# A state-space and FFN chain on eight cores: the first item in halves, sequence 1's parts an item sooner, and its row steps, copies and weight scalings in another order

### What does this kernel compute?

```python
def layer(x):                                   # x: (16, 256, 128) float32
    # 1. selective state space, 128 channels x 32 states
    dt = softplus(x @ dt_w.T + dt_b)
    A  = -exp(log_A)
    b, c = x @ B_w.T + B_b, x @ C_w.T + C_b
    for t in range(256):
        h = exp(A * dt[t]) * h + (dt[t] * x[t]) * b[t]
        y[t] = sum_n(h * c[t]) + D_skip * x[t]
    x = layernorm(x + y)
    # 2. Fourier-domain product along the channels, then layernorm
    x = layernorm(x + real(ifft(fft(x) @ (w_freq_real + 1j * w_freq_imag))) + bias)
    # 3. RWKV time mix: key, value, gate; two decayed sums over time
    xx = shift_by_one(x)
    k, v, r = (mix(x, xx, m) @ W.T for each of key, value, gate)
    kc = exp(min(k, 60)); out = sigmoid(r) * decayed(kc * v) / (decayed(kc) + 1e-8)
    x = layernorm(x + out @ Wo.T)
    # 4. gated FFN, width 352; inputs and weights rounded to FP4 in blocks of 16
    h = silu(q(x) @ q(w_gate).T) * (q(x) @ q(w_up).T)
    return layernorm(x + q(h) @ q(w_down).T)
```

### What was edited?

Item 0 is spread, decayed, driven and scanned in two halves of 256 columns, in banks of their own; the remainder of `u` is taken between the halves. The by-part selectors are copied by GpSimd instead of VectorE. Sequence 1's `positive`, `dt`, `u`, parts and remainders each come one item sooner. The quotient of the FFN weights comes behind read 0 instead of read 2, the steps of their rounding are placed anew, and the scaling back is in three pieces, the first (384 of 1120 columns) in item 29. Behind the items `fourier_rows(1)` comes ahead of the half inverse, `squares2(1)` ahead of `up_weights`, `down_weights` behind `x2_rows(2)`, and 4 warming products take the place of 8. In the FFN the third chunk of the transposed hidden rows has a semaphore of its own, and in the last tile the copy of the first two chunks waits for these two alone.

```diff
-W_GRIDS = {7: 0, 8: 1, 13: 2, 15: 3}
-W_SUMS = {14: 0, 16: 1, 17: 2, 18: 3}
-W_DIFFS = {19: 0, 24: 1, 26: 2, 28: 3}
+W_GRIDS = {4: 0, 7: 1, 8: 2, 13: 3}
+W_SUMS = {12: 0, 14: 1, 16: 2, 18: 3}
+W_DIFFS = {19: 0, 23: 1, 25: 2, 27: 3}
+W_SCALED = (0, WGU // 2, WGU, WQN)
+W_BACK = 29
+DT_HALF, U_HALF = Y_BANK
@@ GpSimd, before its copy of sel
+            pool.wait_ge(s_second, 16)
+            for j in range((NM - NF) // 2):
+                nc.gpsimd.tensor_copy(selp[:, j, :, :, :], ident...).then_inc(selp_g, 1)
@@ GpSimd, in the loop over the items, behind read(i)
-                if i == 2:
+                if i == 0:
                     pool.wait_ge(w_steps, 3)
                     nc.gpsimd.tensor_tensor(blocks(wn[:, :]), blocks(wq[:, :]), spread(wri[:, :]), ALU.mult).then_inc(w_pool, 1)
-                if i == 5:
+                if i == 4:
                     second_dt_u()
-                if i == 7:
+                if i == 6:
                     second_rest()
-                if i == 9:
+                if i == 8:
                     lowest(1)
+                if i == W_BACK:
+                    back_on_scales(*W_SCALED[0:2])
...
-            back_on_scales(0, WGU)
-            back_on_scales(WGU, WQN)
+            back_on_scales(*W_SCALED[1:3])
+            back_on_scales(*W_SCALED[2:4])
             rsqrt(0, 1, sq1, rs1)
@@ ScalarE
+            def decay_first():
+                g0, g1 = ITEMS[0][0]
+                act.wait_ge(half_dt, 1)
+                nc.scalar.activation(av[0][:, 1:SEQ], bank[DT_BANK[0]][:, 1:SEQ], ACT.Exp,
+                                     scale=asc[:, g0:g0 + 1]).then_inc(half_decay, 1)
+                act.wait_ge(dt_sp, 1)
+                nc.scalar.activation(av[0][:, SEQ + 1:T], bank[DT_HALF][:, 1:SEQ], ACT.Exp,
+                                     scale=asc[:, g1:g1 + 1]).then_inc(decay_ok, 1)
...
-                if i == 9:
+                if i == 8:
                     split_high(1)
-                if i == 11:
+                if i == 10:
                     split_middle(1)
...
             gate_weights()
+            squares2(1)
             up_weights()
-            squares2(1)
             squares2(2)
-            down_weights()
             x2_rows(1)
             x2_out(1)
             x2_rows(2)
+            down_weights()
             key(1)
@@ VectorE
             first_b()
-            first_rest(1, uu, hi_u, lo_u)
-            selectors_by_part()
+            def item_first():
+                c = seq_cols(0)
+                dve.wait_ge(b_ok, 1)
+                dve.wait_ge(half_u, 1)
+                half = bank[U_BANK[0]][:, 0:SEQ]
+                nc.vector.tensor_tensor(half, half, brep[:, c], ALU.mult).then_inc(half_drive, 1)
+                dve.wait_ge(half_drive, 1)
+                dve.wait_ge(half_decay, 1)
+                nc.vector.tensor_tensor_scan(hh[0][:, 0:SEQ], av[0][:, 0:SEQ], half, 0.0, ALU.mult, ALU.add).then_inc(half_state, 1)
+                first_rest(1, uu, hi_u, lo_u)
+                dve.wait_ge(u_sp, 1)
+                half = bank[U_HALF][:, 0:SEQ]
+                nc.vector.tensor_tensor(half, half, brep[:, c], ALU.mult).then_inc(drive_ok, 1)
+                dve.wait_ge(drive_ok, 1)
+                dve.wait_ge(decay_ok, 1)
+                nc.vector.tensor_tensor_scan(hh[0][:, SEQ:T], av[0][:, SEQ:T], half, 0.0, ALU.mult, ALU.add).then_inc(state_ok, 1)
...
             dve.wait_ge(g_prep, 2 + 3 * NSEQ + NB)
-            drive(0)
-            scan(0)
+            item_first()
             weight_scales()
...
-                if i == 5:
+                if i == 4:
                     positive(1)
...
             denominator(0)
+            fourier_rows(1)
             first_half_inverse()
-            fourier_rows(1)
             fourier_rows(2)
@@ TensorE
+            def spread_first():
+                c = seq_cols(0)
+                lhs = [sel32[:, g, :, :].rearrange("p d n -> p (d n)") for g in ITEMS[0][0]]
+                pe.wait_ge(sel_v, 1)
+                pe.wait_ge(dt_ok, 1)
+                mm(bank[DT_BANK[0]][:, 0:SEQ], lhs[0], dtt[:, c]).then_inc(half_dt, 1)
+                pe.wait_ge(u_ok, 1)
+                mm(bank[U_BANK[0]][:, 0:SEQ], lhs[0], uu[:, c]).then_inc(half_u, 1)
+                mm(bank[DT_HALF][:, 0:SEQ], lhs[1], dtt[:, c]).then_inc(dt_sp, 1)
+                mm(bank[U_HALF][:, 0:SEQ], lhs[1], uu[:, c]).then_inc(u_sp, 1)
...
@@ h_transpose(t)
-                ins.then_inc(h_tr[t], 1)
+                    if j == NFT - 1 or (t == NT - 1 and j == NFT - 2):
+                        ins.then_inc(h_tr[t], 1)
@@ down(t)
-                pe.wait_ge(hqT_ok[t], 2)
+                pe.wait_ge(hqT_ok[t], 1)
                 for j, (f, n) in enumerate(FCH):
+                    if j == NFT - 1:
+                        pe.wait_ge(hqT_rest[t], 1)
...
             down_transposes()
             pe.wait_ge(kv_ok, 1)
-            keep_warm(8, V_BANK[0])
+            keep_warm(4, V_BANK[0])
             x2_transpose(1)
```

More of the change, by code:

```diff
@@ L213, in build @@
         p_prep = sem("tensor_prep")
-        sel_v = sem("selectors_vector"); selp_v = sem("selectors_by_part"); bc_g = sem("bc_weights_repeated"); sel_g = sem("selectors_gpsimd"); w_steps = sem("weight_quant_vector"); w_pool = sem("weight_quant_gpsimd")
+        sel_v = sem("selectors_vector"); selp_g = sem("selectors_by_part"); bc_g = sem("bc_weights_repeated"); sel_g = sem("selectors_gpsimd"); w_steps = sem("weight_quant_vector"); w_pool = sem("weight_quant_gpsimd")
         w_grid = sem("weight_grid"); base_ok = sem("grid_base")
@@ L222, in build @@
         moved = sem("parts_moved")
+        half_dt = sem("item0_half_dt_spread"); half_u = sem("item0_half_u_spread"); half_decay = sem("item0_half_decay"); half_drive = sem("item0_half_drive"); half_state = sem("item0_half_state")
         dt_sp = sem("dt_spread"); u_sp = sem("u_spread"); decay_ok = sem("decay"); drive_ok = sem("drive")
@@ L240, in build @@
         gu_mm = sems("gate_up", NT); hg_ok = sems("silu", NT); h_v = sems("h_quant_vector", NT)
-        h_q = sems("h_quotient", NT); h_s = sems("h_scaled_back", NT); h_tr = sems("h_transposed", NT); hqT_ok = sems("h_transposed_out", NT)
+        h_q = sems("h_quotient", NT); h_s = sems("h_scaled_back", NT); h_tr = sems("h_transposed", NT); hqT_ok = sems("h_transposed_out", NT); hqT_rest = sems("h_third_chunk_out", NT)
         z4_mm = sems("ffn_rows", NT); sq4 = sems("norm4_squares", NT); rs4_ok = sems("norm4_rstd", NT)
@@ L324, in _ @@
                                   .to_broadcast([P, 2, DL, NST])).then_inc(bc_g, 1)
+            pool.wait_ge(s_second, 16)
+            for j in range((NM - NF) // 2):
+                nc.gpsimd.tensor_copy(selp[:, j, :, :, :], ident.rearrange("p (q d) -> p q d", q=QD)
+                                      [:, :, DL * (j + 1):DL * (j + 2)].unsqueeze(3)
+                                      .to_broadcast([P, QD, DL, NST])).then_inc(selp_g, 1)
             nc.gpsimd.tensor_copy(sel[:, :, :, :], id4.rearrange("p (g d) -> p g d", d=DL).unsqueeze(3)
@@ L687, in h_out @@
                 if t < NT - 1:
-                    nc.scalar.activation(hqT[t][0:96, 2 * P:3 * P], bank[UP_BANK[t]][0:96, 2 * P:3 * P], ACT.Copy).then_inc(hqT_ok[t], 1)
+                    nc.scalar.activation(hqT[t][0:96, 2 * P:3 * P], bank[UP_BANK[t]][0:96, 2 * P:3 * P], ACT.Copy).then_inc(hqT_rest[t], 1)
             def squares4(t):
@@ L703, in _ @@
             for i in range(NI):
-                decay(i)
+                if i:
+                    decay(i)
                 if i == 0:
+                    decay_first()
                     split_middle(0)
                     first_c()
-                if i == 9:
+                if i == 8:
                     split_high(1)
-                if i == 11:
+                if i == 10:
                     split_middle(1)
@@ L812, in first_rest @@
                 nc.vector.tensor_tensor(rest[:, k, c], whole[:, c], part[:, k, 0, c], ALU.subtract).then_inc(lo, 1)
[L814 to L820, removed]
             def first_dt_u():
@@ L844, in _ @@
             first_b()
-            first_rest(1, uu, hi_u, lo_u)
-            selectors_by_part()
+            def item_first():
[14 more added lines that the diff above has]
+                nc.vector.tensor_tensor_scan(hh[0][:, SEQ:T], av[0][:, SEQ:T], half, 0.0, ALU.mult, ALU.add).then_inc(state_ok, 1)
             def drive(i):
-                if i == 0:
-                    dve.wait_ge(b_ok, 1)
                 if i == N0:
@@ L1013, in last_h_out @@
             def last_h_out(t):
-                dve.wait_ge(h_tr[t], 1)
-                nc.vector.tensor_copy(hqT[t][0:96, 2 * P:3 * P], bank[LAST_CHUNK_BANK][0:96, 2 * P:3 * P]).then_inc(hqT_ok[t], 1)
+                dve.wait_ge(h_tr[t], 2)
+                nc.vector.tensor_copy(hqT[t][0:96, 2 * P:3 * P], bank[LAST_CHUNK_BANK][0:96, 2 * P:3 * P]).then_inc(hqT_rest[t], 1)
```

(21 more changed lines are left out.)

### Where does the old version spend its time?

How to read it: one execution, slowest core, us unless ns; L and a number is a source line. 1 busy time by engine, 2 the same in 40 slices (tenths; PEclk the granted TensorE clock), 3 DMA queues, 4 the chain that set the end, 5 groups by cost and what they waited for, 6 DMA issues and landing times.

```text
span 106.0 us, 1715 instructions; the slowest of 8 cores (104.5 to 106.0 us)
## 1 busy us (share of the span) xinstructions
PE 81.2 (77%) x536; PEld 49.2 (46%) x536; DVE 91.6 (86%) x149; ACT 68.6 (65%) x200; POOL 71.6 (68%) x93
## 2 busy tenths in 40 slices
PE   5999877958698579787435747989797958896960
PEld 3568665424154128342111216557495525545750
DVE  4449999999999999999999999989679788999810
ACT  4068773995999964958488333377688684454581
POOL 3231806999999999899999999995408500474631
PEclk9999999999999967999999999999999999999999
DMA  2993221000012100000000000000000000000011
GB/s 50 215 261 141 51 54 31 0 0 9 18 32 49 41 15 6 0 0 0 0 0 0 0 0 6 0 0 0 3 0 0 0 0 9 0 0 0 0 48 51
DMA packets 3081, 2.89 MB, mean 27 GB/s; under 512 B 512, under 2 KB 2688, under 8 KB 3072
## 3 DMA queue, kind: packets, MB, share of 16 engines
q1 hardware_dynamic: 3072, 2.78, 10.7%
HBM read 1.73 MB, written 0.26 MB: 19 GB/s over the span
## 4 chain that ended last, share of the span: by engine, by line
DVE 27%; POOL 25%; issue 18%; PE 13%; ACT 7%; DMA 5%; SPq 2%; POOLq 1%; DVEq 0%; ACTq 0%
POOL pp L363 14%; PE bank L1082 11%; DVE bank L856 6%; DVE hh L864 5%; DMA first<-in_first 4%; POOL wn L426 2%; DMA du<-part 2%; POOL rstd L371 2%; SPq L301 2%; DVE ham L985 2%; ACT squared L609 1%; PE bank L1308 1%; POOL part L334 1%; POOL rest L344 1%; DVE hv L981 1%
## 5 line engine op out<-in xcount | busy, mean ns | idle before, releaser
L363 POOL TENSOR_TENSOR pp<-hh,crep 128x512 f32<-128x512 f32 x31 | 39.1, 1273 | 5.8 <-DVE hh L864 5.0
L864 DVE TENSOR_TENSOR_SCAN hh<-av,bank 128x512 f32<-128x512 f32 x32 | 38.6, 1210 | 0.0
L497 ACT ACTIVATE av<-bank,asc 128x255 f32<-128x255 f32 x64 | 26.8, 474 | 12.8 <-PE bank L1082 12.8
L1082 PE MATMUL bank<-du,sel 128*128 128x256 bf16 x104 | 18.9, 287 | 12.6 <-DVE hh L864 11.6
L856 DVE TENSOR_TENSOR bank<-bank,brep 128x512 f32<-128x512 f32 x32 | 21.6, 678 | 0.2
L1082 PEld LDWEIGHTS bank<-du,sel 128*128 128x128 bf16 x104 | 7.6, 100 | 24.9 <-DVE hh L864 17.2
L1082 PE MATMUL bank<-idle 128*128 128x512 bf16 (+1 forms) x56 | 13.7, 389 | 1.2 <-DVE idle L787 1.2
L1082 PE MATMUL bank<-pp,first 128*32 128x256 f32 x128 | 10.9, 405 | 0.0
L1082 PEld LDWEIGHTS bank<-idle 128*128 128x128 bf16 x56 | 6.1, 111 | 5.4 <-DVE idle L787 1.2
L389 POOL TENSOR_TENSOR hn<-hv,hri 128x352 f32<-128x352 f32 x3 | 2.8, 935 | 7.4 <-DVE hri L990 7.4
L371 POOL TENSOR_TENSOR rstd<-ss,nhalf 128x1 f32<-128x1 f32 (+1 forms) x9 | 5.9, 659 | 2.5 <-ACT squared L609 2.5
(11 more groups left out here) (169 smaller groups left out, 164.2 us busy)
## 6 DMA issues: line engine op xcount, KB each, us to landing
du<-part SPq DMA_DIRECT2D x24, 32.0 KB, 1.9
mat<-in_mats SPq DMA_DIRECT2D x1, 640.0 KB, 8.5
wq<-in_wq SPq DMA_DIRECT2D x1, 560.0 KB, 7.4
first<-in_first SPq DMA_DIRECT2D x1, 269.0 KB, 3.7
out_rows<-yo SPq DMA_DIRECT2D x4, 64.0 KB, 1.6
first<-in_first SPq DMA_DIRECT2D x1, 222.0 KB, 3.5
```

The source lines that it names most:

```text
L363: nc.gpsimd.tensor_tensor(seqs(pp[i % NH][:, :]), seqs(hh[i % NH][:, :]), slots(crep, i), ALU.mult).then_inc(read_g, 1)
L497: ins = nc.scalar.activation(a[:, k, 1:SEQ], dt[:, k, 1:SEQ], ACT.Exp, scale=asc[:, g:g + 1])
L864: nc.vector.tensor_tensor_scan(hh[i % NH][:, :], av[i % NB][:, :], bank[U_BANK[i % NU_BANK]][:, :], 0.0, ALU.mult, ALU.add).then_inc(state ...
L1082: return nc.tensor.matmul(o, lhsT, rhs, start=start, stop=stop, **kw)
```

### How long did it take before?

| what | value |
|---|---|
| time, median of 2 runs | 107.86 us (107.61 to 108.11) |
| time of the profiled execution | 107.78 us |
| its span on the slowest core | 106.0 us (cores 104.5 to 106.0) |
| VectorE busy | 91.6 us (86%) |
| TensorE busy | 81.2 us (77%) |
| GpSimd busy | 71.6 us (68%) |
| ScalarE busy | 68.6 us (65%) |
| one scan, 128x512 | 1.21 us; one drive 0.68 us; one read on GpSimd 1.27 us |
| first scan of item 1 | at 15.09 us |
| last scan ends | at about 68.3 us |
| granted clock of TensorE, 38 to 42 us | 0.61; 1.00 from 42 to 106 us |
| TensorE on the chain from 75.98 to 83.7 us | 1.16 + 1.35 + 2.03 us |

### Did it help?

Faster: a run takes 0.84% less time than it did.

The changed kernel takes 106.8 us (median of 18 runs) where the kernel before takes 107.93 us (median of 16 runs beside them): ratio 0.9916, 95% interval 0.9894 to 0.9938. By the ratio that is 0.91 us off 107.93 (0.67 to 1.14 by the interval). The ratios leave out runs in which some cores were slowed by a lower clock and the medians don't; with the scaling out of item 29 three runs of six are left, and the profiled runs of that kernel and of the new order alone are read on their undisturbed cores.

A forecast was written before the change was run, and what follows sets the result against it. VectorE was taken as the bound through the 32 items, then a chain through all four engines; 0.4 + 0.35 + 0.3 + 0.1 = 1.15 us off 107.86 gives 106.7 us, range 106.0 to 107.6 us.

The forecast's parts named there:

- the start: Up to the first scans: selector copies off VectorE give 0.76 us, halving costs about 0.3 us; net gain about 0.4 us.
- the seam: Between the sequences: two drives come late (1.87 and 1.91 us) for sequence 1's parts; landing sooner gains 0.35 us.
- behind the items: After the last item: sooner first scales and Fourier rows of sequence 1, less a later GpSimd read; net gain 0.3 us.
- the tail: End of the kernel, last tile of the FFN: the split waits give 0.1 us.
- The strongest way to a slower kernel: TensorE, with four warming products fewer, could fall from 2.4 to 1.2 GHz at 74 us, giving about 109 us.

### Why the forecast held, and which of its steps did not

The forecast was 106.7 us with a gain of 1.15 us, made of 0.4 at the start, 0.35 at the seam, 0.3 behind the items and 0.1 in the tail. Measured: 106.8 us, ratio 0.9916 (0.9894 to 0.9938), a gain of 0.91 us. The total was right, but partly by luck: only the term of the tail held in size and reason. The start gained less than forecast and lost on half of the cores, the seam's 0.35 us is a cost of some cores and not of the kernel, and behind the items a gain of 0.57 us and a cost of 0.3 us that was to have been a help came out near the forecast net.

**The main cause is the new order behind the items** (sequence 1's first Fourier rows ahead of the half inverse, its squares ahead of the up copy, the down copies behind its rows, 4 warming products instead of 8). Put alone into the kernel before, it gives a ratio of 0.9952 (0.9914 to 0.9989), 107.17 us; taken alone out of the changed kernel, it leaves 0.998 (0.9948 to 1.0012), 107.57 us. On all eight cores the stretch from the last scan to the last output copy is shorter by 0.57 us with it (35.39 to 34.82 us). Sequence 1's first Fourier rows had stood behind a half inverse of 0.95 us, and its rows behind three down copies; now its clamp comes 7.2 us behind the first clamp instead of 7.8, and VectorE's idle time ahead of it falls from 0.77 to 0.16 us. (The clamps are the steps that limit the key, `kc`: the first is that of sequence 0, the other that of sequence 1's first tile.) How this divides between the rows, the copies and the four warming products fewer wasn't tried.

**Behind the items: net size right, one reason wrong.** The forecast had 0.3 us net: it saw that the early third of the weight scaling delays GpSimd's last read, but counted on sooner scales of sequence 1 in return. The order is worth 0.57, and the scaling in item 29 takes about 0.3 back: it pushes GpSimd's last read into VectorE's own, which takes 1.08 us instead of 0.76. GpSimd's first scale of sequence 1 gains nothing from it: it starts 1.60 us behind the copy of `y` where it started 1.64 us behind it before, since it now waits for ScalarE's squares. With that scaling taken back behind the items, VectorE's read was 0.76 us again and the stretch to the end 0.18 us shorter than in the changed kernel (the other 0.15 us went to two scans of VectorE that then lay under the scaling); the kernel's ratio of 0.9896 (0.9851 to 0.994) is too wide to show it in the time.

**The start: 0.4 us forecast, at most 0.25 found, and only on half of the cores.** From the first sum to the second item's scan it was 7.86 us; after, 7.61 us on four cores and 7.98 to 8.12 us on the other four. The step that failed is the price of taking the selector copies off VectorE. On the four good cores the copies gave 0.67 us from start to start (9.28 to 9.95 us in the kernel before), not 0.76, and the halves cost some 0.44 us, not 0.3: drive and scan took 0.43 + 0.69 us twice where one of each took 0.69 + 1.22, which is 0.28 us more from start to start, and the first drive begins 0.56 us behind the start of the instruction ahead of it, where the next one had followed at 0.40.

On the other four cores GpSimd, which copies the selectors instead (1.17 us, and on three of these cores a wait of 0.59 to 0.88 us for their load), is late with its next copy. Where that ended after 7.2 us, VectorE's first sum, which reads two operands from SBUF, took 0.80 to 0.93 us instead of 0.43, and ended 0.27 or 0.28 us behind GpSimd's recorded end on each of these cores. In the kernels that kept these copies on GpSimd but had the order, the scaling or the parts put back, nine more cores had a sum stretched to 0.49 to 0.82 us, each with the same 0.27 or 0.28 us. With the start put back the sum took 0.42 or 0.43 us everywhere.

The Trainium skill, page "SBUF — State Buffer", section "SBUF: two separate sides", says that a VectorE operation with two SBUF inputs and a GpSimd operation that reads SBUF take a shared pair of ports as an exclusive lock, whichever starts first. This case agrees three times: the sum waits for the copy, VectorE's last read (1.08 us) waits for GpSimd's, and behind the items VectorE's scan of `kc`, 128x256 with both operands in SBUF, takes 1.08 us before and 1.17 after under GpSimd's scaling, where a first-half scan of that size took 0.69. Drives and scans, which have one operand in PSUM, keep 0.68 and 1.21 us under GpSimd's reads.

**The seam: size right for the slowest core, wrong as a cost of the kernel.** The forecast read two long steps of 1.87 and 1.91 us on the slowest core and took them for parts that land too late. TensorE did wait for those parts at 37 us on all eight cores (0.32 to 0.95 us), but six of them lost nothing or next to nothing: from item 1's first scan to the end of the last one they took 52.77 to 52.86 us. Only where the granted clock then fell to 0.50, that is to 1.2 GHz, did VectorE lose time: 0.39 us on one core, 0.11 us on another.

The time is that of the slowest core, so it counts. What fits this: with the new order alone and with the whole change the median core is the same, 104.6 us, and the slowest of a run is 105.4 and 105.0 us; that the seam makes this difference was not shown apart from the start and the tail. Nor does the move work by itself. Alone in the kernel before it made that kernel slower, ratio 1.0076 (1.006 to 1.0093): ScalarE waited up to 0.57 us for `dt`, `u` and remainders that GpSimd, which still had the 2.1 us quotient to do, didn't have yet, TensorE waited 1.21 us for ScalarE, and the clock fell at 30 us instead. Taken out of the changed kernel it cost the whole gain (0.9998, 0.9961 to 1.0035): TensorE's wait grew to 2.26 us on one core and the clock fell on six. In that kernel the forecast's reason is in part right: on the core with 2.26 us VectorE waited 0.97 us for products that ran at full clock. The sooner parts and the other moves in the item loop have to come together; that the sooner quotient is the one that counts, and not the earlier places of the rounding steps, is read from the trace and was not tried apart. In the changed kernel two cores of eight still lose 0.21 and 0.29 us, with the clock at 0.50 from 30 to 32 us.

**The tail** gave 0.12 us (from VectorE's last copy to the last output copy 2.58 us before, 2.46 after), as forecast.

The sum closes on the stretch behind the items: 35.39 - 0.57 (order) - 0.12 (tail) + 0.32 (VectorE's read) = 35.02 us, measured 34.99 to 35.03. The tail's 0.12 us is read from the traces before and after; it was not put back alone.

**The strongest way to a slower kernel**, a clock that falls with half the warming products, did not come: the granted clock is 1.00 on all eight cores in every stretch from 66 to 102 us, and the first products on the chain behind the warming ones take 1.16 us as before.

### What carries over to other kernels?

Read a suspected wait on all cores, not only on the slowest: here TensorE's wait stood on eight cores and the stall of VectorE on two, those whose clock fell, and yet the time of the kernel hangs on the slowest. Work moved to GpSimd is not free for VectorE when both read SBUF: look at which operations of VectorE with two SBUF operands it will lie beside, and place it under those with one in PSUM. When an item's work is moved sooner on one engine, look at every queue that holds a wait for it, for an engine that works in order passes the wait on to work that has nothing to do with it.

### What did the runs show that was not expected?

- A move that helps as a part of the change (0.9 us lost when it is taken out) costs 0.8 us when it is made alone (ratio 1.0076, 108.31 us).
- After a wait of TensorE of 0.92 to 0.95 us the granted clock fell to 0.50 on two cores of the kernel before and stayed at 1.00 on five, in one and the same execution (the eighth core waited 0.32 us and kept 1.00). With sequence 1's parts an item later in the changed kernel it fell on six of eight; the two that kept it had waited 0.46 and 1.30 us, while one fell after 0.89 us. At half clock four spread products took 1.04 us instead of 0.61.
- The first sum of VectorE ended 0.27 us behind the recorded end of GpSimd's copy (7.53 and 7.26 us on one core, 7.95 and 7.68 on another). As the sum alone takes 0.42 us, its work began, by that estimate, about 0.15 us before that recorded end.
- GpSimd waits too. Its scaling of 384 columns took 0.85 us in item 29 and 1.28 to 1.30 us behind the items, where VectorE's read lies beside it.
